# A decoder kernel whose second cross attention makes its first group's keys, values and tables in the stage before

**Profile.** The page is one execution under the profiler, slowest core; times in us unless marked ns, Lnnn a source line. Parts: engine busy times, 40 slices in busy tenths (PEclk is TensorE's granted clock), DMA queues, the critical chain, the costliest instruction groups (busy, mean ns, idle before and its releaser), DMA issues. The chain is left out here.

```text
span 1374.5 us, 32764 instructions
## 1 busy us (share of the span) xinstructions
PE 1022.2 (74%) x12748; PEld 848.9 (62%) x12748; DVE 764.6 (56%) x2116; ACT 554.2 (40%) x1077; POOL 612.0 (45%) x793
## 2 busy tenths in 40 slices
PE   8956888888573599999727699999999984118730
PEld 4434566666472399999717588888889873015520
DVE  3666789898586633333396434555455543762215
ACT  3334555553220277777413233445444441004410
POOL 0003565655331467776531443445453420056864
PEclk9987999999655599999958768999899896558865
DMA  9002101000010011111222100100111000001324
GB/s 391 34 1 83 48 25 47 25 2 2 1 39 23 11 45 49 45 49 46 61 87 93 65 2 3 40 21 21 39 39 40 9 25 18 0 4 41 42 30 129
DMA packets 42359, 61.01 MB, mean 44 GB/s; under 512 B 5329, under 2 KB 34516, under 8 KB 40800
## 3 DMA queue, kind: packets, MB, share of 16 engines
q1 hardware_dynamic: 31968, 45.78, 9.7%
q0 software_dynamic: 10240, 13.12, 4.5%
HBM read 44.21 MB, written 15.20 MB: 43 GB/s over the span
## 5 line engine op out<-in xcount | busy, mean ns | idle before, releaser
L949 DVE TENSOR_REDUCE x_peak<-ps 128x4 f32<-128x308 f32 x256 | 113.1, 475 | 146.1 <-PE ps L865 143.6
L864 PE MATMUL ps<-x_kB,x_qT 32*128 32x256 f32 x512 | 157.4, 475 | 8.6 <-POOL x_kB L1118 5.4
L694 POOL TENSOR_TENSOR x_d<-x_r,x_m 128x648 f32<-128x648 f32 x64 | 105.9, 1656 | 80.6 <-DVE x_m L557 80.6
L883 PE MATMUL ps<-x_qT,x_kB 32*128 32x128 f32 (+1 forms) x1280 | 139.2, 334 | 1.5 <-ACT x_mT L1086 1.2
L149 POOL TENSOR_SCALAR veps<-mv 128x4 f32<-128x4 f32 x64 | 14.6, 228 | 256.5 <-DVE mv L144 256.4
L1561 DVE TENSOR_TENSOR tile_h<-tile_g,ps 128x512 f32<-128x512 f32 x72 | 49.5, 688 | 118.8 <-PE ps L1507 118.8
L1058 ACT ACTIVATE x_pT<-ps 128x512 f32<-128x512 f32 x128 | 76.4, 597 | 89.7 <-PE ps L886 86.5
L883 PEld LDWEIGHTS ps<-x_qT,x_kB 32*128 32x128 f32 (+1 forms) x1280 | 110.7, 203 | 2.4 <-issue 1.4
L865 PEld LDWEIGHTS ps<-x_kB,x_qT 32*128 32x128 f32 x512 | 104.2, 216 | 3.1
L1588 POOL DMA_INDIRECT moe_y<-tile_y,rt_dst x72 | 73.0, 1014 | 46.0 <-issue 31.3
L645 ACT ACTIVATE x_pT<-ps 128x768 f32<-128x768 f32 x64 | 51.8, 810 | 100.1 <-PE ps L491 99.9
(11 more groups left out here) (351 smaller groups left out, 2742.2 us busy)
## 6 DMA issues: line engine op xcount, KB each, us to landing
x_ctx<-ctx_win SPq DMA_DIRECT2D x8, 768.0 KB, 4.5
x_ctx<-ctx_rep SPq DMA_DIRECT2D x8, 720.0 KB, 4.9
moe_y<-moe_y SPq DMA_DIRECT2D x16, 256.0 KB, 3.3
expert_w<-w_T SPq DMA_DIRECT2D x3, 1024.0 KB, 6.9
x_T_sb<-x_T SPq DMA_DIRECT2D x2, 1024.0 KB, 7.7
x_tok_sb<-x_tok SPq DMA_DIRECT2D x1, 2048.0 KB, 13.8
expert_w<-gate_T SPq DMA_DIRECT2D x1, 2048.0 KB, 20.6
expert_w<-up_T SPq DMA_DIRECT2D x1, 2048.0 KB, 24.7
```

What stands on the lines that cost most here:

```text
L694: e.tensor_tensor(c_d[:, u % 2, :, :, 0:WIN], windows(u), c_m[:, u % 2, :].unsqueeze(1).unsqueeze(3).broadcast_to([P, 3, 8, WIN]), ALU.sub ...
L864: e.matmul(to[:, :, 0:64].rearrange("p j (t k) -> p j t k", t=2), q_g, first, start=True, stop=True)
L883: e.matmul(ps[0:rows_T, 2 + g, at * S:(at + 1) * S], keys_of(a_kB[:, G % 2, i, :], g, T), a_qT[32 * g:32 * g + 32, G % 2, i * S:(i + 1) * ...
L949: e.tensor_reduce(a_peak[:, b % 2, g, 4 * att:4 * att + 4], ps[:, QUERY_BANKS[u % 3], 0:4 * SK].rearrange("p (j k) -> p j k", j=4), AX.X, ...
```

**Timings so far.**

| what | value |
|---|---|
| median of 3 runs | 1381.06 us |
| the profiled execution's own time | 1376.34 us |
| its span | 1374.5 us |
| TensorE busy | 1022.2 us (74%) |
| VectorE busy | 764.6 us (56%) |
| ScalarE busy | 554.2 us (40%) |
| GpSimd busy | 612.0 us (45%) |
| granted TensorE clock, mean | 0.829 |

**Reference program.**

```python
# x: (32, 128, 128), ctx: (32, 77, 128)
x = layernorm(x + retention(x))
x = layernorm(x + cross_attention(x, ctx))
x = layernorm(x + dense_moe(x))
# memory: S = x_t . x_(s-1) scaled by the decay mask M, applied to v
v = x @ W_write.T
x = layernorm(x + (x + alpha * ((S * M) @ v) @ W_read.T))
# second cross attention
q, k, v = x @ Wq.T, ctx @ Wk.T, ctx @ Wv.T          # 2 x 16 heads of 4; values 16 x 8
a = softmax(q1 k1 / 2) v - lam * softmax(q2 k2 / 2) v   # lam from exp(sum(lq*lk))
a = a * rsqrt(mean(a*a) + eps) * subln_w * (1 - lam_init)
x = layernorm(x + a @ Wp.T + bp)
x = layernorm(x + expert_choice_moe(x))
```

**Change tried.** Context buffers, keys, spread keys, values, the tables and the small scalars of the second cross attention get a scope of their own, below the buffers of the memory stage. Each function of the second cross attention gets an `early` part that is called within the memory stage: on TensorE, VectorE and ScalarE ahead of the memory products, on GpSimd the tables first and then one head of keys ahead of each group's norm. The context's first two loads go ahead of the loads of the expert weights. The queries stay, and so does all of the later groups.

```diff
+        a1_early = ExitStack()
+        a_kT = sb("x1_kT", [P, GB, SK], scope=a1_early)
+        a_kB = sb("x1_kB", [P, 2, GB, 8 * SK], scope=a1_early)
+        a_V = sb("x1_V", [P, 2, 4, GB, C], scope=a1_early)
...
+        ctx_r = sb("x1_ctx", [P, 2, GB, 360], scope=a1_early)
...
         a1_scope = ExitStack()
         a_qT = sb("x1_qT", [P, 2, GN], scope=a1_scope)
...
-            uses = {2: {("q", 0): 0, ("V0", 0): 1, ("V4", 0): 2}, 3: {("k", 0): 0, ("V1", 0): 1}}
+            uses = {2: {("V0", 0): 0, ("V4", 0): 1, ("q", 0): 2}, 3: {("k", 0): 0, ("V1", 0): 1}}
...
# x1_tensor
-            for what in ("q", "k", "V0", "V1", "V4"):
-                misc(-1, what, 0)
+            if early:
+                for what in ("k", "V0", "V1", "V4"):
+                    misc(-1, what, 0)
+                return
+            misc(-1, "q", 0)
...
# x1_vector
+            if early:
+                chain = Link(e, A.init, AB.init + 3)
+                e.wait_ge(L.later, LATER)
+                e.wait_ge(A.init, AB.init + 3)
+                for a in range(2):
+                    chain(e.tensor_tensor(lw[:, 4 * a:4 * a + 4], lams[:, 2 * a, :], lams[:, 2 * a + 1, :], ALU.mult))
+                for a in range(2):
+                    chain(e.tensor_reduce(lw[:, 8 + a:9 + a], lw[:, 4 * a:4 * a + 4], AX.X, ALU.add))
+                for what in ("V0", "V1", "V4"):
+                    values_of(what, 0)
+                e.wait_ge(A.lam, AB.lam + 1)
...
+                return
...
# x1_scalar
+            if early:
+                misc("k", 0)
+                e.wait_ge(A.init, AB.init + 7)
+                e.activation(lw[:, 10:12], lw[:, 8:10], ACT.Exp).then_inc(A.lam, 1)
+                return
             misc("q", 0)
...
         def memory_sync(e):
+            x1_early_sync(e)
             e.dma_start(w1, D["w1_T"]).then_inc(L.moe1, 16)
...
         def memory_tensor(e):
             e.matmul(ps[:, 7, 0:P], W("w_write"), W("w_read"), start=True, stop=True).then_inc(Y.wc_full, 1)
+            x1_tensor(e, early=True)
+            for what in ("V1", "V4"):
+                e.wait_ge(emptied(what, 0), empties(what, 0) + 1)
             e.wait_ge(Y.wc, 1)
...
         def memory_scalar(e):
             e.activation(m_sm[:, 0:1], col("decay"), ACT.Exp, scale=-1.0).then_inc(Y.act, 1)
             e.activation(m_sm[:, 4:5], col("log_alpha"), ACT.Exp).then_inc(Y.act, 1)
+            x1_scalar(e, early=True)
             e.wait_ge(Y.chain, 2)
...
         def memory_vector(e):
...
             chain(e.reciprocal(m_sm[:, 2:3], m_sm[:, 1:2]))
+            x1_vector(e, early=True)
             e.wait_ge(Y.act, 4)
...
         def memory_gpsimd(e):
+            x1_gpsimd(e, early="tables")
             for G in range(NG):
+                x1_gpsimd(e, early=range(G, G + 1))
                 layer_rstd(e, LN_AT["mem"] + G, G)
```

More of the change, by code:

```diff
@@ L445, in build @@
                     USE7[job_] = len(USE7)
+        X_END = (len(USE7), len(USE7), *[NU] * 7, NB, NB // 2, NB // 2, NB // 2, NG, 2, 2, 2 * NG)
         def x0_tensor(e):
@@ L741, in build @@
         A, AB = second_life("x1", A_NAMES, R, R_END)
+        a1_early = ExitStack()
+        a_kT = sb("x1_kT", [P, GB, SK], scope=a1_early)
+        a_kB = sb("x1_kB", [P, 2, GB, 8 * SK], scope=a1_early)
+        a_V = sb("x1_V", [P, 2, 4, GB, C], scope=a1_early)
+        a_part = sb("x1_parts", [P, 2, 4, 32], BF16, scope=a1_early)
+        a_less = sb("x1_less", [P, 8 * SK], BF16, scope=a1_early)
+        ctx_r = sb("x1_ctx", [P, 2, GB, 360], scope=a1_early)
+        ident16 = sb("x1_ident16", [P, P], BF16, scope=a1_early)
+        lw = sb("x1_lw", [P, 12], scope=a1_early)
+        neg_lam = sb("x1_neg_lam", [P, 1], scope=a1_early)
+        sub_w = sb("x1_sub_w", [P, 1], scope=a1_early)
         a1_scope = ExitStack()
         a_qT = sb("x1_qT", [P, 2, GN], scope=a1_scope)
-        a_kT = sb("x1_kT", [P, GB, SK], scope=a1_scope)
-        a_kB = sb("x1_kB", [P, 2, GB, 8 * SK], scope=a1_scope)
-        a_V = sb("x1_V", [P, 2, 4, GB, C], scope=a1_scope)
         a_peak = sb("x1_peak", [P, 2, 4, 8], scope=a1_scope)
-        a_part = sb("x1_parts", [P, 2, 4, 32], BF16, scope=a1_scope)
         a_rest = sb("x1_rest", [P, 2, 4, 8], scope=a1_scope)
         a_mT = sb("x1_mT", [P, 2, S], BF16, scope=a1_scope)
-        a_less = sb("x1_less", [P, 8 * SK], BF16, scope=a1_scope)
-        ctx_r = sb("x1_ctx", [P, 2, GB, 360], scope=a1_scope)
-        ident16 = sb("x1_ident16", [P, P], BF16, scope=a1_scope)
         a_pT = sb("x1_pT", [P, 2, 4, 5, S], scope=a1_scope)
@@ L762, in build @@
         a_cN = sb("x1_cN", [P, GN], scope=a1_scope)
-        lw = sb("x1_lw", [P, 12], scope=a1_scope)
-        neg_lam = sb("x1_neg_lam", [P, 1], scope=a1_scope)
-        sub_w = sb("x1_sub_w", [P, 1], scope=a1_scope)
         a1_scope.close()
@@ L820, in empties, with x1_tensor @@
             return AB.free2 + USE2[what, g] if (what, g) in USE2 else AB.free3 + USE3[what, g]
-        def x1_tensor(e):
+        def x1_tensor(e, early=False):
             def misc(w, what, g):
@@ L940, in x1_tensor, with x1_vector @@
                     turn_peaks(w + 1)
-        def x1_vector(e):
+        def x1_vector(e, early=False):
             def peaks(b, s, n):
@@ L992, in add_up @@
                 layer_stats(e, LN_AT["x1"] + G, G, x_tile(G))
[L994 to L1006, removed]
+            if early:
[9 more added lines that the diff above has]
+                e.wait_ge(A.lam, AB.lam + 1)
+                chain(e.tensor_scalar(lw[:, 8:9], lw[:, 10:11], LAM_INIT, -1.0, ALU.add, ALU.mult))
+                chain(e.tensor_tensor(neg_lam[:, :], lw[:, 8:9], lw[:, 11:12], ALU.add))
+                chain(e.tensor_scalar(sub_w[:, :], col("subln_w"), 1.0 - LAM_INIT, None, ALU.mult))
+                return
             for w in range(-1, A_LAST):
@@ L1025, in x1_vector, with x1_scalar @@
                         add_up(job[1])
-        def x1_scalar(e):
+        def x1_scalar(e, early=False):
             def misc(what, G):
@@ L1086, in peaks_in @@
                 e.copy(a_mT[:, b % 2, :], ps[:, 4, 0:S]).then_inc(A.mT_free, 1)
+            if early:
[3 more added lines that the diff above has]
+                return
             misc("q", 0)
-            misc("k", 0)
-            e.wait_ge(A.init, AB.init + 7)
-            e.activation(lw[:, 10:12], lw[:, 8:10], ACT.Exp).then_inc(A.lam, 1)
             for w in range(-1, A_LAST):
@@ L1105, in x1_scalar, with x1_gpsimd @@
                     peaks_in(w + 1)
-        def x1_gpsimd(e):
+        def x1_gpsimd(e, early=None):
             def spread_keys(G, js):
@@ L1147, in combine @@
                 e.tensor_tensor(a_LL[:, G % 2, q], a_L[:, b % 2, 0, :], a_L[:, b % 2, 1, :], ALU.mult).then_inc(A.z, 1)
[L1149 to L1160, removed]
+            if early == "tables":
+                e.memset(a_part[:, :, :, :], 0.0).then_inc(A.init, 1)
+                e.tensor_copy(ident16[:, :], ident).then_inc(A.init, 1)
+                for a in range(2):
+                    for k in range(2):
+                        c0 = 256 * a + 128 * k
+                        e.tensor_copy(a_less[:, c0:c0 + P].rearrange("p (j k) -> p j k", j=4),
+                                      less[:, 4 * a:4 * a + 4].unsqueeze(2).broadcast_to([P, 4, 32]))
+                e.tensor_copy(a_less[:, 512:616].rearrange("p (j k) -> p j k", j=8),
+                              less.unsqueeze(2).broadcast_to([P, 8, 13])).then_inc(A.init, 1)
+                e.wait_ge(A.init, AB.init + 1)
+                e.wait_ge(L.later, LATER)
+                return
+            if early:
+                spread_keys(0, early)
+                return
             for w in range(-1, A_LAST):
@@ L1173, in x1_gpsimd, with x1_early_sync, x1_sync @@
                     split(w + 1)
-        def x1_sync(e):
+        def x1_early_sync(e):
             for G in range(2):
                 e.dma_start(ctx_r[:, G, :, :], D["ctx_rep"][:, group(G), :]).then_inc(ctx_in[G], 16)
+        def x1_sync(e):
             for G in range(NG):
@@ L1187, in x1_left @@
             e.wait_ge(emptied("renew", NG - 1), empties("renew", NG - 1) + 1)
+        Y = signals("mem", "chain act mask wc_full wc v_full v s_full s out added")
+        y_scope = ExitStack()
+        wc = sb("mem_wc", [P, P], scope=y_scope)
+        m_sm = sb("mem_scalars", [P, 6], scope=y_scope)
+        mT = sb("mem_mask", [P, P], scope=y_scope)
+        mT0 = sb("mem_exp", [P, P], scope=y_scope)
+        vC = sb("mem_v", [P, 2, GB, C], scope=y_scope)
+        sM = sb("mem_s", [P, 2, GB, S], scope=y_scope)
@@ new lines, in build, with memory_sync, memory_tensor @@
+        y_scope.close()
+        a1_early.close()
+        def memory_sync(e):
+            x1_early_sync(e)
+            e.dma_start(w1, D["w1_T"]).then_inc(L.moe1, 16)
+            e.dma_start(w3, D["w3_T"]).then_inc(L.moe1, 16)
+            e.dma_start(w2, D["w2_T"]).then_inc(L.moe1, 16)
+        def memory_tensor(e):
```

(110 more changed lines are left out.)

**Effect.** New time over old: 0.9909, so faster.

| | before | after |
|---|---|---|
| median | 1377.37 us (20 runs) | 1366.76 us (20 runs) |
| lowest to highest | 1366.46 to 1385.24 | 1356.41 to 1379.49 |
| ratio, 95% interval | | 0.9909 (0.9887 to 0.993) |
| profiled span, clock | 1374.5 us, 0.829 | 1362.3 us, 0.836 |

The change makes the kernel 0.9% faster. In span these are 1376.4 us for the kernel before (99 runs) and 1365.9 us for the changed one (43 runs), 10.6 us apart with a standard error of 1.2.

The account below looks back on a forecast made before the run. The prediction took GpSimd's key spreading to hold up the first score and VectorE to fill the memory stage. Saving 10.7 us of wait less 4.5 of delay gives 6.2; with 4.5 for the clock, 1370 us, range 1358 to 1379.

Parts of the forecast that it names:

- The wait saved: Start of the second cross attention: the first score product can follow the queries at about 768 us, saving some 10.7 us of waiting.
- the value work lay hidden in the gap: Before the first score product: TensorE's and VectorE's value work lay inside the wait, so removing it adds nothing to the gain.
- The delay of the memory stage: Start of the memory stage: its products start near 734.5 us instead of 729.98, costing 4.5 us.
- which I let cancel: Start of the memory stage: value products slower at half clock, but raising TensorE's clock before the memory products; net nothing.
- The context landed as forecast: Start of the memory stage: values masked 8.8 us after the stage edge as in the old place, the context's landing included.
- VectorE passes the delay on: Memory stage: VectorE is busy 4.93 of 5 us, so the 4.5 us delay passes through to the stage's end.
- GpSimd has room: Memory stage: GpSimd can take one head of keys per group.
- The clock: Second cross attention: without the gap the clock, 0.50 after it, may stay high; at most some 8 us, counted as 4.5.

**Why the prediction was right, and where one step was off.**

1370 us with 1358 to 1379 was forecast and 1366.76 us measured, a ratio of 0.9909 (0.9887 to 0.993). The outcome holds, one term was too small, and one mechanism was not what I thought. That the sizes meet so well is partly luck. The forecast saved 10.7 us, 6.2 by the waits and 4.5 by the clock; the mean spans are 10.6 us apart, of which the waits are 5.2 and the rest goes with the clock. And 1370 was counted from a median of 3 runs that lay 3.7 us above the one of 20 runs.

**Main cause.** The key spreading of the first group, eight heads of 1.3 us on GpSimd, no longer stands between the memory stage and the first score product. The wait from the last copy of x to that product fell from 12.86 us to 1.98. With the keys alone put back the wait was 10.6 us again and the mean span was 1373.9 us instead of 1365.9. The price is a memory stage that begins later. From the start of the memory stage to the first score of the cross attention it took 54.3, 54.4 and 56.3 us in three traces before, and 49.0, 50.7 and 49.7 us after: 5.2 us less on average, and the two ranges don't overlap. That is half of the 10.6 us between the mean spans; the other half is less time of TensorE at half clock (below).

**The wait saved: right.** Forecast 10.7 us, measured 11.1 on the average of three traces each (13.4 to 2.3 us). That the value work lay hidden in the gap was read rightly too.

**The delay of the memory stage: mis-sized.** Forecast 4.5 us, measured 6.6 (5.5 us from the stage edge to the first product before, 12.1 after, averages of three traces). The failed step is "which I let cancel": the value products would run slower at half clock but raise the clock for the memory products. The context landed as forecast; the first value product started 4.4 us behind the edge, 4.5 in the old place. From there to the last masked value it took 6.4 us (averages of three traces), where the forecast had 4.4, since sixteen products took 3.75 us at half clock against 2.02 in the old place of the trace read. What came back was 0.7 us: TensorE waited 2.61 us for VectorE, the memory products then began at half clock in one trace (2.05 us for eight against 2.07) and in the two others wholly or partly at full clock (1.13 and 1.73), and from the first of them to the stage's end it took 35.4 us instead of 36.1. So 2.0 us against 0.7 did not cancel. With the values alone put back, the first product came 6.97 us behind the edge, so about 5 us of the delay are the values and their masking. That variant was not faster in the end, since behind the queries the values are bare as well and its first score came 7.5 us after the last copy. The value work had been free because the key spreading hid it, and it cost 5 us in both places tried without that cover.

**VectorE passes the delay on, GpSimd has room: right.** VectorE stayed busy for 4.90 of 5 us, the stage ended 5.9 us later behind its edge (the 6.6 of delay less the 0.7), and GpSimd still waited 0.84 us for VectorE behind five of the eight heads of keys.

**The clock: near in size, by luck; the reason was not shown.** I counted 4.5 us because without the gap the clock "may stay high". From every run's span and granted clock one can work out its time at half clock, 2 x span x (1 - clock). A straight line over 202 runs of all kernels, with an offset for each kernel, gives 0.37 us of span per us at half clock. The kernel before spends 476.2 us (standard error 1.7) at half clock on average, the changed one 459.9 (2.7). By the line that is 6.0 us of the gain; the offset is the other 4.6 (0.4), near the 5.2 us from the stage edge to the first score. The split is rough: for the kernel with only the keys put back the line's offset is 0.6 us (0.7) above the kernel before, where its trace is 3.0 us longer from edge to first score.

But it is not the gap as such. With fillers in the gap of the kernel before and nothing moved, the time from the first score to the third row's peaks was 26.6 us in both traces instead of 28 to 33, and yet the mean span over 24 runs was 1375.9 us against 1376.4 (standard error of the difference 2.1). In these two traces the rest of the stage took 315.4 and 305.6 us, 299 to 306 without fillers. And the changed kernel had a slow start of 33.4 us in one trace of three without the gap.

The Trainium skill, in "TensorE: Matmul & The Clock Gate", section "What's actually happening", says that the window over which TensorE's activity is watched runs freely and doesn't reset when a kernel starts, so that the same kernel meets it at another phase in each run. The traces agree in so far as one and the same changed kernel took 26.7, 33.4 and 26.5 us for the same three rows.

**What stays open.** Why the changed kernel spends 16 us less at half clock. In three traces each, the start is 2.6 us shorter on average and the rest 5.6 us. That rest took 295.8, 299.0 and 299.1 us after, 305.6, 305.7 and 299.3 before, with the same instructions. But it also took 305.6 us in the changed kernel with its first row filled, where no gap stands ahead of it, and 299.3 us with the values put back. The traces don't show whether the difference comes from the start, from when the stage is reached, or in part from chance; no run moved the stage in time alone. The three traces after are 15.1 us shorter than the three before, 4.5 more than the means over all runs, so some of what they differ by is chance.

**What to carry to other kernels.**

When work is pulled out of a wait, ask what else the wait was hiding: here the keys were worth moving, since GpSimd was idle for them elsewhere, while the values, free under the keys' cover, cost 5 us at the head of the stage before and as much behind the queries. Filling an idle stretch of TensorE can win time right behind it and show no saving over the whole, so such a gain has to be measured over the whole kernel and over many runs; here a first dozen said 0.9941 and a second 1.0029. Where runs of one kernel lie 25 us apart, splitting them by their time at half clock shows, if roughly, a change of 5 us that single ratios blur.

**What the runs showed of the hardware.**

- A stretch of half clock comes back. From the sixth row of the batch on, a row of the second cross attention takes 9.4 to 10.5 us at full clock (7.8 and 8.4 us for two near the end) and most often 14.3 us where such a stretch falls into it, which happened only in the last row of a group. In the first trace with the gap filled it came in six groups in a row (14.26 us each), in the first trace of the kernel before in three in a row (14.25, 14.26, 14.25 us); in the second trace with the gap filled it came three times, a fourth time at 12.7 us, and then stayed away. Within one trace it tends to repeat at the same place, and six of them against two are some 16 us of span.
- A filler product that costs about 0.22 us at full clock (22 in 4.91 us) costs 0.45 at half (9 in 4.02 us). Fillers put in to keep the clock up are paid double once it has fallen: with the first row of scores filled, that row took 13.75 us instead of 6.4 to 8.3.
- Half clock was cheaper than half speed. A stretch of 10.2 us in a late row made that row 4.06 us longer (14.26 against 10.20), where 5.1 us would be lost if all of the row's work were TensorE's at half speed, and the line over all runs has 0.37 us per us. I read that as the share of waits and of the other engines' work in the row; no run took it apart.
